# AdaLN block with 16-head attention and top-k expert routing: combination by single head groups, LayerNorm 2 scaled behind its transposition, a seven-way search, first stacks in two halves

## The diff under test

- Batch 0's copies into the stacks are cut in two: the even head pairs first (`NEAR`, spread over two issuing engines), the odd ones later (`FAR`). The heads are regrouped so that the first two head groups use even pairs only; the rows of `wo` are loaded in eight pieces to match. ScalarE issues the copies of K's near halves and of the shift rows.
- VectorE combines one head group at a time, and its order within a batch is new.
- LayerNorm 2's rows are transposed before the scale and shift; these are applied to the transposed copy by columns, with `cb_t` and `sb_t`. The rows for the experts are scaled as before. In the last batch this lies behind the normalisation of both halves.
- The search has 5 + 6 rounds with up to six candidates: VectorE counts against three, ScalarE sums signs against three, and TensorE adds `blk_h` times the signs to the same totals. The rounds are unrolled; the two loops go. ScalarE runs one gelu on a constant after them.

```diff
...
-HI_ROUNDS, LO_ROUNDS, UNROLL = 7, 8, 3
+WAYS = ((7, 7, 7, 7, 7), (7, 7, 7, 7, 7, 4))
+STEPS = [[int(np.prod(w[r + 1:])) for r in range(len(w))] for w in WAYS]
+ROUNDS = [(half, r, WAYS[half][r] > 4) for half in range(2) for r in range(len(WAYS[half]))]
+HI_ROUNDS = len(WAYS[0])
...
+        NEAR, FAR = slice(0, None, 2), slice(1, None, 2)
+
+        def first_terms(eng, stack, part_of, parts, i, hps, done):
+
+            for t in range(TERMS):
+                if part_of[t] == i:
+                    eng.dma_start(stack[0][t:P:SLOTS, hps, :], parts[i][hps, :]).then_inc(done, 16)
+
+        def head_pair(hg, half):
+
+            return HP // 2 * (hg % 2) + SIDES * half + hg // 2
+
...
+            def first_q(i):
+
+                sp.wait_ge(s["q_split"], PART_STEPS[i])
+                hold(sp)
+                first_terms(sp, q_aug, Q_PART, q_parts, i, NEAR, near_in)
...
+            for i in range(PARTS):
+                first_q(i)
+            for i in range(PARTS):
+                first_terms(sp, q_aug, Q_PART, q_parts, i, FAR, qk_in[0])
             sp.wait_ge(s["gate_rows"], 5)
             sp.dma_start(mod_dram[0, :].rearrange("(b c d) -> b c d", b=B, d=D), mod_rows).then_inc(s["rows_out"], 16)
+            for i in range(PARTS):
+                sp.wait_ge(s["k_split"], PART_STEPS[i])
+                hold(sp)
+                first_terms(sp, k_aug, K_PART, k_parts, i, FAR, qk_in[0])

             def body(b):
                 if first(b):
...
-            for t in range(TERMS):
-                if K_PART[t] == 0:
-                    act.dma_start(slot_rows(k_aug[0], t), k_parts[0][:, :]).then_inc(qk_in[0], 16)
+            first_terms(act, k_aug, K_PART, k_parts, 0, NEAR, near_in)
+            act.wait_ge(s["mod_t_done"], 2)
+            nc.scalar.activation(sb_t[:, :], m_bank[:, 2 * B:3 * B], ACT.Copy).then_inc(s["mod_t_read"], 1)
+            nc.scalar.activation(cb_t[:, :], m_bank[:, 3 * B:4 * B], ACT.Copy, bias=1.0).then_inc(s["mod_t_read"], 1)
             act.wait_ge(s["mod_done"], 1)
             nc.scalar.activation(mod_rows, pv_ps[0:B, 0, :].rearrange("b (c d) -> b c d", d=D), ACT.Copy
                                  ).then_inc(s["mod_read"], 1)
+            for i in range(1, PARTS):
+                act.wait_ge(s["k_split"], PART_STEPS[i])
+                hold(act)
+                first_terms(act, k_aug, K_PART, k_parts, i, NEAR, near_in)
+            act.wait_ge(s["mx_read"], MX + 2)
+            act.dma_start(shift_rows(q_aug[0]), shift[0][:, :]).then_inc(sh_in[0], 16)

             def body(b):
...
+                nc.scalar.activation(h2_t[:, half_cols(i)], h2t_half[i], ACT.Identity, bias=sb_t[:, B - 1:B],
+                                     scale=cb_t[:, B - 1:B]).then_inc(s["h2t_ready"], 1)
             router_exp(Batch(B - 1))
...
+            def count_signs(n, half, src):
+
+                act.wait_ge(s["cand_ready"], n + 1)
+                with nc.allow_low_precision(reason="even whole numbers up to 256"):
+                    for j in range(3):
+                        nc.scalar.activation(signed[j], src, ACT.Sign, bias=cand[half][:, 4 + j:5 + j], scale=-1.0,
+                                             accum_out=signs[:, j:j + 1]).then_inc(s["signs_ready"], 1)
+
+            act.wait_ge(s["hi_ready"], 1)
+            for n, (half, r, more) in enumerate(ROUNDS):
+                if half == 1 and r == 0:
+                    act.wait_ge(s["lo_ready"], 1)
+                if more:
+                    count_signs(n, half, (hi16, lo_key)[half])
+            nc.scalar.activation(warm[:, :], cst[:, 0:1], ACT.Gelu_apprx_tanh)
...
             for i in range(2):
                 at = half_tiles(i)
                 pool.wait_ge(s["aggr2"], T * (B - 1) + (i + 1) * T // 2)
@@ -734,7 +789,6 @@
...
-            gate2(bl)
...
+            def combine(b, hg):
+
+                c = NG * b.n + hg
+                count = HG * T
+                dve.wait_ge(s["pv_ready"], c + 1)
+                tv = pv_sb[:, hg % 2, :].rearrange("p (a c) -> p a c", c=VC)
                 nc.vector.scalar_tensor_tensor(tv[:, :, 2 * DK + 1], tv[:, :, 2 * DK], CLIP, tv[:, :, 2 * DK + 1],
...
-                nc.vector.tensor_tensor(attn[:, :, hg * DK:(hg + n) * DK].rearrange("p a (i c) -> p i a c", i=n),
-                                        nn[:, 0:count, 0, :].rearrange("p (i a) c -> p i a c", i=n),
-                                        nn[:, 0:count, 1, :].rearrange("p (i a) c -> p i a c", i=n),
-                                        ALU.add).then_inc(s["attn_ready"], 1)
+                nc.vector.tensor_tensor(attn[:, :, hg * DK:(hg + 1) * DK], nn[:, 0:count, 0, :], nn[:, 0:count, 1, :], ALU.add
+                                        ).then_inc(s["attn_ready"], 1)
...
+                    dve.wait_ge(s["h2t_done"], b.n)
                 normalise(xhat2, x1[b.par], mv2, rs2, "xhat2_ready")

             def h2_t_out(b):
                 dve.wait_ge(s["h2t_done"], b.n + 1)
-                nc.vector.tensor_copy(h2_t[:, :], m_bank).then_inc(s["h2t_ready"], 1)
+                nc.vector.tensor_scalar(h2_t[:, :], m_bank, cb_t[:, pick(b.n)], sb_t[:, pick(b.n)],
+                                        ALU.mult, ALU.add).then_inc(s["h2t_ready"], 1)
...
-                    combine(pv, 2)
+                    combine(pv, 3)
                     attn_t_out(pv)
                 if b.n >= 2:
...
                     k_split(nx, m_bank)
+                combine(b, 0)
                 if hp:
                     residual1(pv)
                 pv_out(b, 1)
                 if hn:
+                    largest_sums(nx)
+                if hp:
+                    statistics2(pv)
+                if hn:
                     bound(nx)
+                combine(b, 1)
                 if hp:
                     ln2_apply(pv)
-                combine(b, 0)
                 if hn:
                     v_out(nx)
                     row_maxima(nx)
                 pv_out(b, 2)
+                if hp:
+                    h2_t_out(pv)
                 if b.n + 2 < B:
                     ln1(b.plus(2))
                 if hp:
-                    h2_t_out(pv)
+                    logits(pv)
                 if b.n + 2 < B:
                     ln1_apply(b.plus(2))
-                if hp:
-                    logits(pv)
+                combine(b, 2)
                 if last(b):
-                    combine(b, 2, 1)
                     router(pv)
                     pv_out(b, 3)

             batches(dve, body)
             bl = Batch(B - 1)
-            combine(bl, 3, 1)
-
-            up = cst[:, C_COL:C_COL + 4]
...
+            def first_candidates(half):
+
+                nc.vector.tensor_scalar(cand[half][:, :], up, float(STEPS[half][0]), 0.5, ALU.mult, ALU.subtract
+                                        ).then_inc(s["cand_ready"], 1)
...
+            nc.vector.memset(half_n[:, 0:3], 0.0).then_inc(s["search_set"], 1)
+            nc.vector.memset(half_n[:, 3:6], float(RW // 2)).then_inc(s["search_set"], 1)
+            nc.vector.tensor_scalar(blk_h[:, :], blk[:, :], -0.5, None, ALU.mult).then_inc(s["search_set"], 1)
+            first_candidates(0)
             for i in range(2):
                 xhat2_half(i)
+            for i in range(2):
                 h2_half(i)
             logits(bl)
...
+            def search_round(n, half, r, more, src):

                 c = cand[half]
-                dve.wait_ge(s["cand_ready"], n + (r + half + 1))
+                dve.wait_ge(s["cand_ready"], n + 1)
                 for j in range(1, 4):
                     nc.vector.tensor_scalar(junk[j], src, c[:, j:j + 1], 0.0, ALU.is_ge, ALU.add,
                                             accum_out=cnt[:, j - 1:j]).then_inc(s["cnt_ready"], 1)
...
-                nc.vector.tensor_scalar(step[:, :], step[:, :], 0.25, None, ALU.mult).then_inc(s["step_ready"], 1)
-                dve.wait_ge(s["step_ready"], n + (r + 2 * half + 3))
-                nc.vector.scalar_tensor_tensor(ahead[:, :], up, step[:, 1:2], c[:, 0:1].to_broadcast([P, 4]),
-                                               ALU.mult, ALU.add).then_inc(s["ahead_ready"], 1)
-                if between:
-                    between()
-
-                dve.wait_ge(s["tot_done"], n + (r + 1))
-                nc.vector.tensor_scalar(ge3[:, :], m_ps[:, 0, 0:3], enough, 0.0, ALU.is_ge, ALU.add,
+                if r + 1 < len(STEPS[half]):
+                    nc.vector.tensor_scalar(ahead[:, :], up, float(STEPS[half][r + 1]), c[:, 0:1], ALU.mult, ALU.add
+                                            ).then_inc(s["ahead_ready"], 1)
+                else:
+                    nc.vector.tensor_scalar(ahead[:, 0:1], c[:, 0:1], 0.5, None, ALU.add).then_inc(s["ahead_ready"], 1)
+                if n == 0:
+                    others()
+                ways = 6 if more else 3
+                dve.wait_ge(s["tot_done"], n + 1)
```

(107 more changed lines are left out.)

67 lines of the change are left out of this document (28 added, 39 removed).

## The computation

```python
h = _layernorm(x, axis=-1) * (1 + ca) + sa
x = x + ga * attention(h)          # ga: sign kept, size at least 0.25; gb too
h = _layernorm(x, axis=-1) * (1 + cb) + sb
x = x + gb * ffn(h)
# attention: probs = softmax(QK/sqrt(8)); out = (0.5*probs + 0.5*probs without key 0, renormalised) @ V
# ffn:
route_prob = softmax(xf @ Ws + bs, axis=-1).T
route_vals, routes = top_k(route_prob, 512)
xin = xf[routes]
h = gelu(einsum('ekd,edf->ekf', xin, W1) + b1[:, None, :])
out = (einsum('ekf,efd->ekd', h, W2) + b2[:, None, :]) * route_vals[..., None]
final = zeros((4096, 128)).at[routes.reshape(-1)].add(out.reshape(-1, 128))
```

## Where the time went without the edit

| | |
|---|---|
| time, median of 3 runs | 451.41 us (450.72 to 452.15) |
| profiled execution: its own time, its span | 450.14 us, 448.3 us |
| busy: PE, ACT, DVE, POOL | 334.7, 284.2, 271.8, 192.7 us |
| first exponential starts | 24.91 us |
| attention ends (last L1487) | 271.20 us |
| 60 to 285 us: PE, ACT, DVE busy | 206.56, 204.58, 158.75 us |
| search: first count starts, last candidate written | 286.18, 318.84 us |
| granted TensorE clock, 60 to 285 us; 285 to 340 us | 0.97; 0.50 |
| one search round (start of its first count to the next one's) | 302.24 to 304.27 us |
| one count in it (128x256) with its accumulator, spacing | 0.41 us |
| ScalarE's table load ahead of the first gelu | 1.28 us, at 336.08 |
| copies into the stacks, from issue to landing, median | 2.5 (Q), 2.7 (K) us |
| shift rows of batch 0 cleared (L915) | 19.65 us |

### One profiled run, no edit

The page is one execution under the profiler, slowest core; times in us unless marked ns, Lnnn a source line. Parts: engine busy times, 40 slices in busy tenths (PEclk is TensorE's granted clock), DMA queues, the critical chain, the costliest instruction groups (busy, mean ns, idle before and its releaser), DMA issues.

```text
span 448.3 us, 8443 instructions
## 1 busy us (share of the span) xinstructions
PE 334.7 (75%) x2939; PEld 118.8 (26%) x2939; DVE 271.8 (61%) x828; ACT 284.2 (63%) x332; POOL 192.7 (43%) x194
## 2 busy tenths in 40 slices
PE   2489999999998999999999993200129998197840
PEld 2222223222222222232232221000026554043320
DVE  5629487669668677776785277699885554041100
ACT  5379999999998999999999991000005444033210
POOL 6728235236146144342351032000045788888664
PEclk9979999999999999999999996555557999589885
DMA  5642323042061160340430102400012565355322
GB/s 144 143 193 82 110 66 103 26 142 74 26 194 47 50 165 28 91 123 5 132 85 3 62 11 74 138 4 1 0 36 74 149 143 102 60 98 104 47 23 23
DMA packets 40880, 35.67 MB, mean 80 GB/s; under 512 B 4444, under 2 KB 38524, under 8 KB 40708
## 3 DMA queue, kind: packets, MB, share of 16 engines
q1 hardware_dynamic: 33540, 28.00, 21.7%
q0 software_dynamic: 6144, 6.43, 8.6%
q10 hardware_dynamic: 1152, 0.66, 0.6%
HBM read 13.79 MB, written 8.54 MB: 50 GB/s over the span
## 4 chain that ended last, share of the span: by engine, by line
PE 34%; DVE 20%; POOL 16%; issue 12%; ACT 9%; DMA 6%; DVEq 1%; POOLq 1%; SPq 0%; ACTq 0%
PE acc L1487 16%; PE acc L1473 9%; ACT probs L514 8%; POOL out L768 8%; PE acc L1376 5%; POOL qk_aug L754 5%; DVE qk_aug L1187 4%; DMA out<-qk_aug,idx_out 3%; DVE xhat L804 1%; DVE nn L941 1%; PE acc L1381 1%; PE acc L1655 1%; DVE st L809 1%; DVE pv_sb L927 1%; POOL rs L615 1%
## 5 line engine op out<-in xcount | busy, mean ns | idle before, releaser
L514 ACT ACTIVATE probs<-acc 128x1024 f32<-128x1024 f32 x256 | 238.5, 1072 | 14.0 <-PE acc L1473 13.5
L1487 PE MATMUL acc<-probs,v_aug 128*32 128x512 f32 x1024 | 136.4, 605 | 5.1 <-DVE pv_sb L927 4.2
L1473 PE MATMUL acc<-qk_aug 64*128 64x512 bf16 x512 | 81.1, 386 | 8.5 <-DMA qk_aug<-k_part 7.4
L754 POOL DMA_INDIRECT qk_aug<-h_rows,idx_in x32 | 33.0, 1030 | 64.2 <-issue 59.4
L768 POOL DMA_INDIRECT out<-qk_aug,idx_out x32 | 51.8, 1618 | 14.5 <-issue 9.2
L927 DVE STREAM_TRANSPOSE pv_sb<-acc 128x512 f32<-128x512 f32 x32 | 22.6, 706 | 25.7 <-PE acc L1487 25.6
L1473 PEld LDWEIGHTS acc<-qk_aug 64*128 64x128 bf16 x512 | 17.0, 94 | 76.5 <-ACT probs L514 59.2
L1487 PEld LDWEIGHTS acc<-probs,v_aug 128*32 128x32 f32 x1024 | 20.2, 108 | 55.8 <-issue 33.2
L561 ACT ACTIVATE qk_aug<-acc 128x256 f32<-128x256 f32 x2 | 0.8, 384 | 51.4 <-PE acc L1648 51.4
L633 POOL CAST q_part<-qf 128x512 bf16<-128x512 f32 x7 | 4.3, 611 | 66.3 <-DVE qf L836 66.3
L1663 PE MATMUL acc<-probs,qk_aug 128*128 128x512 f32 x56 | 28.8, 661 | 0.0
(11 more groups left out here) (192 smaller groups left out, 514.2 us busy)
## 6 DMA issues: line engine op xcount, KB each, us to landing
qk_aug<-q_part SPq DMA_DIRECT2D x48, 128.0 KB, 2.5
qk_aug<-k_part SPq DMA_DIRECT2D x45, 128.0 KB, 2.7
h_rows<-h2e SPq DMA_DIRECT2D x8, 528.0 KB, 3.0
qk_aug<-in_w SPq DMA_DIRECT2D x16, 256.0 KB, 3.6
x_in_sb<-in_x SPq DMA_DIRECT2D x8, 256.0 KB, 2.7
mod_b<-mod_rows SPq DMA_DIRECT2D x1, 2048.0 KB, 7.1
out<-x SPq DMA_DIRECT2D x8, 256.0 KB, 2.4
qk_aug<-h_rows,idx_in POOLq DMA_INDIRECT x32, 2.9
```

The lines of the kernel that those rows point to most:

```text
L514: nc.scalar.activation(probs[u % 4][:, 2 * half:2 * half + 2, :], pairs[(2 * g + half) % PAIRS], ACT.Exp).then_inc(s["exp_done"], 1)
L754: nc.gpsimd.indirect_dma_start(rows[q][:, c, :], None, h2_dram[:, :], bass.IndirectOffsetOnAxis(ap=idx_in[q][:, c:c + 1], axis=0)).then_in ...
L1473: ins = mm(pairs[pair % PAIRS][:, side, :], side_rows(k_aug[b.par], side, hp, slice(kt * P, (kt + 1) * P)), side_rows(q_aug[b.par], side, ...
L1487: ins = mm(pv_bank[32 * j:32 * j + VC, :], v_aug[b.par][:, kt, hg * HG + j, :], probs[u % 4][:, j, :], start=kt == 0, stop=kt == T - 1, sk ...
```

## On the chip

Faster: a run takes 3.3% less time than it did.

The changed kernel takes 436.59 us (435.66 to 437.11), against 451.36 us for the kernel before in the same comparison: a ratio of 0.967 (95% interval 0.965 to 0.970), 14.8 us faster. Its profiled execution spans 434.3 us, 14.0 less than before's 448.3. The forecast was 440.2 us, in a range of 435 to 445.5.

What follows compares the result with a forecast made beforehand. The prediction put four changed stretches on the path that sets the end: start 2, steady attention 3.5, last batch's LayerNorm 2 1.7 and search 4 us. Their sum, 11.2 us, gave 440.2 us, range 435 to 445.5.

Steps and rivals of the forecast that it cites:

- start: Start of attention: with half the bytes needed first, first scores some 2 us earlier, capped by the shift rows.
- steady attention: Middle batches: new order and transpositions not waiting for GpSimd remove 3.5 of ScalarE's 6.1 us of waits.
- end of the last batch: LayerNorm 2 of the last batch: sums and products leave the path ahead of transposition; logits start about 1.7 us earlier.
- search: Threshold search: fifteen rounds become eleven, 32.7 us become 28.7, 4 us less.
- 2.45 us a round: Search: expected length of each of ten longer rounds, with ScalarE ending 0.2 to 0.4 after VectorE and a second matmul adding 0.1.
- 2.2 us between and around: Search: time between and around the rounds, taken as 2.2 us both before and after the change.
- The fear that Sign needs a table load of its own: Search: Sign may need its own table load, offsetting the 0.5 us from moving the gelu load: nothing net.
- TensorE is itself nearly full: Steady attention: ground for counting only 3.5 of ScalarE's 6.1 us of waits as gain.
- the new order and GpSimd's absence ahead of the transposition: Steady attention: order brings combination and columns' copy forward, LayerNorm 2's transpositions skip GpSimd; 3.5 us together.
- The early gelu table: Before the first gelu: its 1.28 us load moves into idle time, worth 0.5, but counted as nothing net.
- The strongest way to the other side: Search and attention: ScalarE's counts take 0.9 us, TensorE's 6.9 us of waits double, start gains nothing: 462 us; slower 0.03.

## Review

### Why the forecast held, and which of its terms were off

The change makes the kernel 14.8 us faster (451.4 to 436.6 us), and two causes carry most of it. One is the search: with the four-way search put back alone the changed kernel took 442.0 us, 5.4 more, and in the traces the search takes 32.0 us with four ways and 25.9 with seven. The other is a pair of edits that help the steady attention only together: VectorE's combination by single head groups in its new order, and LayerNorm 2 transposed ahead of its scaling. With both put back the kernel took 443.9 us, 7.3 more; 5.1 us of that lie in the attention and 1.2 in the end of the last batch.

- Direction and the four places. The forecast said that start, steady attention, end of the last batch and search all lie on the path, and gave 2, 3.5, 1.7 and 4 us. The traces show 1.6, 5.1, 1.4 and 6.7: each gained, and 0.7 us was lost between search and end. The sum, 11.2, was 3.6 short; 440.2 us was forecast with a range of 435 to 445.5.

- The search was the term most mis-sized, 4 us for 6.7. "2.45 us a round" was 2.27: ScalarE's three sums of signs end 0.30 us after VectorE's counts (1.59 against 1.29), in the range given, and the accumulator makes one 0.50 apart, as guessed; but the second matmul adds nothing: it starts 0.05 us after the last sum, where the only matmul of a four-way round starts 0.14 us after the last count, and takes 0.20 for 0.18. Ten rounds make 1.8 us of the error. The other 1.0 is "2.2 us between and around": half a microsecond of that were idle times of VectorE at the two places where the loops jumped back (0.19 and 0.33 us), and VectorE's two side copies in the first round, 0.6 us of it, now lie almost wholly beside ScalarE's sums (2.40 us for that round, 2.66 before). The fear that Sign needs a table load of its own did not come true: the trace has none between the last exponential and the first sum of signs.

- Steady attention was discounted on a wrong ground. ScalarE waited 6.1 us, and the forecast took 3.5, because "TensorE is itself nearly full". But TensorE was busy 28.86 of 30 us in the middle batches and now is busy 29.90: the missing 1.0 us were its own waits for VectorE, at the same moments. From 56 to 266 us ScalarE's waits fell from 6.1 to 0.2 us, and the attention became 5.1 us shorter. Two new waits of 0.28 and 0.21 us came up before 56 us, and 0.3 us is not accounted for. Where two engines are both at 96% and stand still at the same moments, the stop is common, and most of it can be won.

- Why the waits went was named only in half. The forecast listed the new order and GpSimd's absence ahead of the transposition as two things that help; for the steady attention they are one. With LayerNorm 2 scaled by rows again and the new order kept, TensorE waits 7.5 us for GpSimd's shifted rows, a wait that neither the kernel before nor the one after has, and the kernel takes 446.4 us, more than the 443.9 with both undone. The new order delays the normalisation behind a combination; only because the transposition no longer passes through GpSimd's two products (1.3 us each) is there room for that. With the old order put back and the columns kept, the waits of 4.2 us for VectorE's transposed head groups are all back, and the kernel takes 442.9 us.

- The start was forecast at 2 us and gained 1.6, 24.91 to 23.31. Four other kernels with the same work up to there started at 23.39 to 23.95, so the gain is 1.0 to 1.6 us. That is what the first exponential shows; the halved copies carry more. With whole copies in the same issue order the first exponential came at 25.93 and the kernel took 443.2 us, 6.6 more. The attention ended 7.7 us later; 2.2 us of that are the later start, and 5.4 to 5.5 come from a collision that the forecast did not see: GpSimd's long products run while VectorE splits K of batch 1, and four VectorE instructions take 7.39 us instead of 1.70. With those products cut to one batch the time was 437.7 us. The kernel before had the collision too (its square of K took 1.89 us), but had no combination between that work and the next transposition, so TensorE did not wait for it.

- That the changed kernel escapes the collision is luck: nothing in the forecast or the change aimed at it. Its GpSimd is free at 34.77 us but waits 3.50 us for the broadcast of the gates, which is issued at 29.41 us, behind the far halves, and not at 24.86; the product then starts 1.2 us after VectorE's four instructions have ended. Two later ones still fall under the products (0.84 us for 0.18, 2.14 for 0.42), where VectorE has idle time before its next transposition. In the trace of the kernel with the four-way search, the same code up to there, the product started at 37.09 us instead of 38.27, one VectorE instruction took 2.36 us for 0.18, and ScalarE waited 1.2 us.

- How VectorE and GpSimd get in each other's way: a VectorE instruction of the stretched kinds that starts during a long GpSimd product ends just after it. The 128x16 one starts at 42.89 and takes 2.33 us for 0.18, to 45.22; the product ends at 45.16. By the Trainium skill, page "SBUF — State Buffer", section "Who interferes with whom", a VectorE instruction with two SBUF inputs contends with a GpSimd instruction that reads SBUF, and so do casts in a two-port mode, in which whoever issues first has the shared pair of ports for its whole instruction. The trace agrees, in both kinds: the product 0.41 to 1.91 us, the cast 0.42 to 1.50. A transposition out of PSUM beside such a product (at 41.56 us in the kernel before) took 0.70 us, as it does alone.

- The end of the last batch gained 1.4 of 1.7 us. ScalarE's scaled copy takes 0.57 us where the plain one took 0.39, on the chain. The Trainium skill, page "ScalarE: Activation LUTs", section "What ACT_TABLE_LOAD costs", has about 93 ns for each operand that is a column in memory; here two were added for 0.18 us, which agrees. The rest of the chain is now set by GpSimd's second power (0.73 us), for which VectorE waits 0.40.

- The early gelu table was rightly given nothing, for another reason. It moved from 336.08 us, after the first copy of expert rows, to 301.38, into idle time. But the first gelu starts 1.76 us after that copy begins, before and after alike, since TensorE's first product for it is no sooner done. The load had been hidden already.

- The strongest way to the other side did not come: ScalarE's sums take 0.5 us and not 0.9, and VectorE's small instructions cost TensorE nothing.

What stays open: the stretch from search to first expert rows is 0.4 us longer and the experts 0.3, and no run looked at why. In the traces of the variants the stretch behind the first expert rows lasts between 111.4 and 114.3 us, with the same code there. So a difference of a microsecond between two kernels is read here only where the end of the attention or the search shows it too. With LayerNorm 2 by rows and the new order only an execution of 452.4 us was traced; it has the collision of the start as well, and whether the 446.4 us have a part of it is not known.

### What to carry to other kernels

When an engine that looks full and the engine behind it stop at the same moments, count most of those stops as gain (here 5.1 of 6.1 us), and read from the waits which third engine ends them. A new order on one engine and a shorter path on another can be worthless or harmful alone: build them together, and test them together and apart. When a search over thresholds is bound by rounds, let an idle engine count more candidates in each; and before long GpSimd instructions are placed, see which VectorE work they will fall on, since here a start moved by 2.2 us brought 5.4 us more through that.

### What the runs showed of the hardware

A VectorE instruction of 128x16 elements, 0.18 us alone, took 2.33 us beside a GpSimd product of 128x1024, and three others of batch 1's K, beside that and other products, took 5.06 us for 1.52. ScalarE's activation with an accumulator on 128x256 takes 0.49 us and its accumulator read 0.19, of which they overlap so far that three take 1.59; VectorE's three counts take 1.29. A table load took 1.28 us, and the activation behind it started 0.01 us after its end:

```profile
301.38 1.28 ACT L581 ACT_TABLE_LOAD   x1
302.67 0.20 ACT L581 ACTIVATE warm<-cst 128x1 f32<-128x1 f32 x1
```

TensorE's granted clock was 0.50 (1.2 GHz) through last batch's end and search in both kernels, where TensorE was busy 10.39 of 37 us after and 7.27 of 45 before, and 1.00 (2.4 GHz) from 330 to 360 us after and from 344 to 360 us before, among the experts. At the start of the attention, behind a wait of TensorE of 7.4 us before and 5.2 us after, it was 0.50 up to 27 us before and up to 26 us after, and it was 1.00 from 28 and 27 us to 260 us, so it explains next to nothing of the 5.1 us there.
